# Expert rows summed in two chains of two, and weight products into buffers of their own

### What is the reference?

```python
xn = layernorm(x)
s = attention(xn)          # layer 0: softmax over keys, rope, causal; layer 1: linear attention
g = silu(experts(xn))      # a token goes to its 4 best experts, out = sum of 4 weighted expert rows
x = x + s * g
```

### Which lines change?

Layer 0's way back: a token tile's four rows are summed in two chains of two, one into `fsum` and one into the new `fsum2`, so that four chains run side by side in a sequence; DVE adds the two (`row_sums`, step 12) and raises the new semaphore `s_sum`, for which ACT's tanh waits instead of for the transfers. `fsum2` lies in `experts` where `wsgu` comes to lie, so SP waits for the last of these sums before it loads `wsgu` and what follows. The weight columns get a buffer for each of the 8 token tiles; DVE writes all eight before the first gate in layer 0, and six and two in layer 1, and waits for no product. In layer 0 TensorE's up product stands in front of the turn of the next tile, and the weight products come one step later, (0, 1, 2), (3, 4, 5), (6, 7).

```diff
--- before.py
+++ after.py
@@ -175,6 +175,7 @@
         bmat = til[:, 2048:3072].bitcast(fp16).rearrange("p (i k n) -> p i k n", i=NTT, k=TOPK)
         eqt = til[:, 3072:4096].bitcast(fp16).rearrange("p (i k n) -> p i k n", i=NTT, k=TOPK)
         fsum = rou[:, 0:2048].rearrange("p (t n) -> p t n", t=NTT)
+        fsum2 = big[:, 12288:14336].rearrange("p (t n) -> p t n", t=NTT)
         fours = [(rou, big)[n // 2][:, n % 2 * 1024:(n % 2 + 1) * 1024].rearrange("p (k n) -> p k n", k=TOPK) for n in range(4)]
 
         vst = rou[:, 2048:3072].rearrange("p (s t h d) -> p s t h d", s=2, t=2, h=HALF)
@@ -215,8 +216,8 @@
         wtile = sb("wtile", [P, NT1])
         stk = sb("stk", [P, 2, 2, SEQ])
         wbs = [a.bitcast(fp16).rearrange("p (k n) -> p k n", k=TOPK)
-               for a in (til[:, 4096:4480], til[:, 4480:4864], stk[:, 0, :, :].rearrange("p w t -> p (w t)")[:, 0:384],
-                         stk[:, 1, :, :].rearrange("p w t -> p (w t)")[:, 0:384])]
+               for a in [rou[:, 384 * n:384 * (n + 1)] for n in range(4)] + [til[:, 4096:4480], til[:, 4480:4864]]
+               + [stk[:, n, :, :].rearrange("p w t -> p (w t)")[:, 0:384] for n in range(2)]]
         mxs = sb("mxs", [P, 6, 2])
         ahead = sb("tables_ahead", [P, 1])
         rec = sb("rec", [P, 2, HALF])
@@ -300,6 +301,7 @@
             "attn_copied", "attn_turned_back", "recip_ready", "attn_ready", "attnT_done", "attnT_ready",
             "wo_done", "s_read", "half_tanh", "gated"))
         s_four = [sem(f"four_rows_{j}") for j in range(4)]
+        s_sum = sem("rows_summed")
         s_x1 = sem("x1_ready")
         s_x1n = sem("x1_stats")
         s_nmr = sem("shift_ready")
@@ -421,6 +423,7 @@
                 e = slice(c * 4, c * 4 + 4)
                 sp.dma_start(gu1_sb.rearrange("p (e n) -> p e n", e=E1)[:, e, :], gu1[:, e, :]).then_inc(s_w1, 16)
                 sp.dma_start(dn1_sb.rearrange("p (e n) -> p e n", e=E1)[:, e, :], dn1[:, e, :]).then_inc(s_w1, 16)
+            sp.wait_ge(s_sum, BATCH)
             sp.dma_start(wsgu_sb, wsgu).then_inc(s_tab1, 16)
             sp.dma_start(wsdn_sb, wsdn).then_inc(s_tab1, 16)
             sp.dma_start(wo1_sb, wo1).then_inc(s_tab1, 16)
@@ -498,12 +501,14 @@
             def gather_back(s):
 
                 for b in range(BATCH):
-                    for k in range(TOPK):
-                        for i in (2 * b, 2 * b + 1):
-                            ge(po, s_four[i % 4], 64 * (i // 4) + 16 * k)
-                            po.indirect_dma_start(fsum[:, i, :], None, ys_dram[s.n],
-                                                  bass.IndirectOffsetOnAxis(ap=slotu[s.n][:, i * TOPK + k:i * TOPK + k + 1], axis=0),
-                                                  compute_op=ALU.add if k >= 1 else ALU.bypass).then_inc(s_four[i % 4], 16)
+                    for r in range(2):
+                        for half, rows in ((0, fsum), (1, fsum2)):
+                            for i in (2 * b, 2 * b + 1):
+                                k = 2 * r + half
+                                ge(po, s_four[i % 2 * 2 + half], 32 * b + 16 * r)
+                                po.indirect_dma_start(rows[:, i, :], None, ys_dram[s.n],
+                                                      bass.IndirectOffsetOnAxis(ap=slotu[s.n][:, i * TOPK + k:i * TOPK + k + 1], axis=0),
+                                                      compute_op=ALU.add if r else ALU.bypass).then_inc(s_four[i % 2 * 2 + half], 16)
 
             def tiles_stored(s):
                 for j in range(4):
@@ -680,8 +685,7 @@
                 ac.activation(oTs[:, n % 2, :], ps[:, 7, 0:SEQ], ACT.Copy).then_inc(s_oTr, 1)
 
             def gate_tanh(b, j):
-                for i in (2 * b, 2 * b + 1):
-                    ac.wait_ge(s_four[i % 4], 64 * (b // 2 + 1))
+                ac.wait_ge(s_sum, b + 1)
                 ac.activation(ftanh, fsum[:, 2 * b:2 * b + 2, :], ACT.Tanh, scale=0.5).then_inc(s_fe, 1)
 
             run_pairs([(6, 8, values(1)), (-1, 2, stack), (13, 8, gate_tanh), (1, 1, probs(1)), (2, 1, probs_turned_act),
@@ -793,7 +797,7 @@
                     pe.wait_ge(s.wide_read, NTT)
                 pe.wait_ge(s.ab_ready, NTT + 2 + i)
                 for k in range(TOPK):
-                    mm = pe.matmul(ps[:, 7, D:D + 3 * s.NT], amat[:, i, k, :], wbs[i % 4][:, k, 0:3 * s.NT],
+                    mm = pe.matmul(ps[:, 7, D:D + 3 * s.NT], amat[:, i, k, :], wbs[i][:, k, 0:3 * s.NT],
                                    start=(i == 0 and k == 0), stop=(i == NTT - 1 and k == TOPK - 1))
                 mm.then_inc(s.rank_done, 1)
 
@@ -909,7 +913,7 @@
                     mm.then_inc(s.y_done, 1)
 
                 def weights(t, j):
-                    for i in ((0, 1, 2), (3, 4), (5, 6), (7,))[t] if t < 4 else ():
+                    for i in (((0, 1, 2), (3, 4, 5), (6, 7), ()), ((0, 1, 2), (3, 4), (5, 6), (7,)))[s.n][t] if t < 4 else ():
                         place_weights(s, i)
 
                 if s.n == 0:
@@ -917,7 +921,7 @@
                     for m in range(4):
                         mm = pe.matmul(ps[:, 3, m * NT0:(m + 1) * NT0], gub_bf[:, m * P:(m + 1) * P], selc[:, :], start=True, stop=True)
                     mm.then_inc(s.bcol_done, 1)
-                    run_tiles(s, [(0, 1, turn), (0, 1, weights), (1, 1, up), (0, 4, experts), (3, 1, down)])
+                    run_tiles(s, [(1, 1, up), (0, 1, turn), (0, 4, experts), (1, 1, weights), (3, 1, down)])
                 else:
                     run_tiles(s, [(0, 1, turn), (0, 1, weights), (1, 1, up), (0, 4, experts), (2, 1, turn_h), (3, 1, down)])
 
@@ -1233,15 +1237,13 @@
                 NT = s.NT
 
                 def weight_columns(i):
-                    if i >= 4:
-                        ve.wait_ge(s.rank_done, i)
-                    ve.tensor_tensor(wbs[i % 4][:, :, 0:3 * NT].rearrange("p k (a t) -> p k a t", a=3),
+                    ve.tensor_tensor(wbs[i][:, :, 0:3 * NT].rearrange("p k (a t) -> p k a t", a=3),
                                      eqt[:, i, :, 0:NT].unsqueeze(2).broadcast_to([P, TOPK, 3, NT]),
                                      wq[:, i * TOPK:(i + 1) * TOPK, :].unsqueeze(3).broadcast_to([P, TOPK, 3, NT]),
                                      ALU.mult).then_inc(s.ab_ready, 1)
 
                 def work(t, j):
-                    for i in ((0, 1, 2, 3), (4, 5), (6, 7))[t] if t < 3 else ():
+                    for i in ((range(NTT), ()), (range(6), (6, 7)))[s.n][t] if t < 2 else ():
                         weight_columns(i)
                     if t == 3:
                         ve.wait_ge(s.rank_done, 3 + NTT)
@@ -1354,6 +1356,13 @@
                 ve.tensor_tensor(ost.rearrange("p t (h d) -> p t h d", d=DH), o[:, :, :, 0:DH],
                                  rec[:, :, :].unsqueeze(3).broadcast_to([P, 2, HALF, DH]), ALU.mult).then_inc(s_on, 1)
 
+            def row_sums(b, j):
+
+                for c in range(4):
+                    ve.wait_ge(s_four[c], 32 * (b + 1))
+                rows = slice(2 * b, 2 * b + 2)
+                ve.tensor_tensor(fsum[:, rows, :], fsum[:, rows, :], fsum2[:, rows, :], ALU.add).then_inc(s_sum, 1)
+
             def gate0(b, j):
 
                 ve.wait_ge(s_fe, b + 1)
@@ -1378,7 +1387,7 @@
                                 xr[:, bass.ds(b * 2 + tt, 1), :].rearrange("p o n -> p (o n)")).then_inc(s_x1n, 1)
 
             run_pairs([(0, 1, smallest), (2, 1, probs_turned), (13, 8, gate0), (17, 8, row_stats), (13, 8, residual), (15, 8, add_residual),
-                       (7, 4, scale_rows)])
+                       (7, 4, scale_rows), (12, 8, row_sums)])
             ve.wait_ge(s_x1n, NTT)
             for i in range(NTT):
                 ins = ve.bn_aggr(mv[:, i, :], bnst[:, i, :])
```

### Where does the old version spend its time?

One profiled execution on the slowest core, in us unless ns is written; L12 is line 12 of the kernel. 1 busy time (PEld: TensorE's weight loads), 2 busy tenths in 40 slices (PEclk: granted clock), 3 DMA queues, 4 the chain that ended last, 5 costly groups with the idle time before them and its releaser, 6 DMA issues.

```text
span 515.6 us, 10386 instructions
## 1 busy us (share of the span) xinstructions
PE 447.9 (87%) x3068; PEld 351.5 (68%) x3068; DVE 353.5 (69%) x1194; ACT 257.1 (50%) x679; POOL 228.8 (44%) x222
## 2 busy tenths in 40 slices
PE   2986699999999997899997449779999998999886
PEld 1635599999999995667665225358888865566564
DVE  5693547888886664778895158976666654466897
ACT  2461133433343445899996125526666655733521
POOL 1603266666663300545545400066766753177700
PEclk9997889999999999899998959899999999999998
DMA  8705768888888961656855930035665599333301
GB/s 290 309 1 203 263 185 268 265 252 283 259 260 254 283 183 52 152 137 163 213 128 141 276 103 3 0 72 154 179 183 176 179 129 128 101 104 107 101 32 62
DMA packets 43173, 85.51 MB, mean 166 GB/s; under 512 B 6992, under 2 KB 28672, under 8 KB 42480
## 3 DMA queue, kind: packets, MB, share of 16 engines
q1 hardware_dynamic: 31312, 60.98, 36.0%
q0 software_dynamic: 10656, 22.82, 21.7%
q10 hardware_dynamic: 1152, 1.05, 0.6%
HBM read 67.25 MB, written 17.56 MB: 165 GB/s over the span
## 4 chain that ended last, share of the span: by engine, by line
PE 51%; DMA 23%; DVE 13%; issue 7%; POOL 4%; ACT 2%; SPq 0%; POOLq 0%; ACTq 0%; DVEq 0%
PE ps L873 15%; DMA rou<-sorted_rows,slotu 15%; PE ps L906 12%; PE ps L877 6%; DMA til<-xn_rows,gidx 6%; PE ps L858 4%; PE ps L1035 4%; PE ps L760 2%; POOL rou L504 2%; DMA wqkv<-in_wqkv 2%; PE ps L771 1%; POOL til L455 1%; PE ps L888 1%; DVE rou L1200 1%; PE ps L902 1%
## 5 line engine op out<-in xcount | busy, mean ns | idle before, releaser
L455 POOL DMA_INDIRECT til<-xn_rows,gidx x110 | 110.1, 1001 | 138.5 <-PE ps L858 71.5
L873 PE MATMUL ps<-til,experts 128*128 128x128 f32 x752 | 95.8, 282 | 0.0
L873 PEld LDWEIGHTS ps<-til,experts 128*128 128x128 f32 x752 | 91.5, 199 | 0.1
L906 PE MATMUL ps<-experts,til 128*128 (+1 forms) x314 | 88.6, 388 | 0.2
L504 POOL DMA_INDIRECT rou<-sorted_rows,slotu x32 | 45.0, 1408 | 69.7 <-DMA rou<-sorted_rows,slotu 41.7
L597 ACT ACTIVATE til<-ps 128x256 f32<-128x256 f32 x110 | 42.0, 382 | 51.7 <-PE ps L858 46.9
L603 ACT ACTIVATE til<-til 128x256 f32<-128x256 f32 x47 | 19.6, 417 | 89.4 <-DVE til L1263 89.4
L906 PEld LDWEIGHTS ps<-experts,til 128*128 128x128 f32 (+1 forms) x314 | 51.3, 191 | 9.8 <-issue 4.1
L858 PE MATMUL ps<-cst,til 128*128 128x128 f32 x220 | 43.7, 281 | 11.5 <-DMA til<-xn_rows,gidx 11.0
L620 ACT ACTIVATE til<-ps,wtile 128x256 f32<-128x256 f32 x110 | 51.4, 468 | 3.0 <-PE ps L906 2.5
L877 PE MATMUL ps<-experts,til 128*128 x252 | 52.5, 331 | 0.0
(11 more groups left out here) (197 smaller groups left out, 806.4 us busy)
## 6 DMA issues: line engine op xcount, KB each, us to landing
experts<-in_gu SPq DMA_DIRECT2D x47, 512.0 KB, 4.9
sorted_rows<-til SPq DMA_DIRECT2D x110, 128.0 KB, 3.7
experts<-in_gu SPq DMA_DIRECT2D x8, 768.0 KB, 4.9
experts<-in_dn SPq DMA_DIRECT2D x4, 1024.0 KB, 10.1
experts<-in_dn SPq DMA_DIRECT2D x8, 384.0 KB, 7.4
til<-xn_rows,gidx POOLq DMA_INDIRECT x110, 4.6
xr<-in_x SPq DMA_DIRECT2D x2, 512.0 KB, 4.0
xn_rows<-xn ACTq DMA_DIRECT2D x8, 128.0 KB, 5.7
```

Source lines behind the costliest of these rows:

```text
L455: po.indirect_dma_start(xg[:, t % 4, :], None, xn_dram[s.n], bass.IndirectOffsetOnAxis(ap=gidx[:, t:t + 1], axis=0))\
L873: mm = pe.matmul(ps[:, b0, m * P:(m + 1) * P], gw[:, j, k * w + m * P:k * w + (m + 1) * P], xgT[:, j % 2, k, :], start=(k == 0), stop=(k = ...
L906: mm = pe.matmul(ps[:, 6 + j % 2, 0:D], hT[0:s.FP, j % 2, k, :], dn[0:s.FP, bass.ds(e * (s.KF * D) + k * D, D)], start=(s.n == 1 and k == ...
```

### How fast was the old version?

| | us |
|---|---|
| median of 3 runs (510.48 to 514.44) | 514.26 |
| the profiled execution, its own time | 517.4 |
| its span in the profile | 515.6 |

### Did it help?

The edit saved 2.4% of the run time.

The kernel after takes 502.31 us (median of 10 runs, 498.77 to 504.36), the kernel before in the same comparison 514.35 (median of 10, 510.48 to 517.63). The ratio is 0.9762, 95% interval 0.9722 to 0.9801: 12.0 us by the medians, 10.2 to 14.3 by the interval. The forecast was 494.8, range 487 to 503. The direction held. The sum of 19.5 was 7.5 too large. The range held by 0.7 only, and the main case's own range, 489 to 500, did not. None of the rivals that it was widened for came in, so that it held is luck in part.

The account below looks back on a forecast made before the run. It took a mostly TensorE chain, with 15% in transfers fetching expert rows back, to bound the kernel. Savings of 4.7 + 13.1 + 1.7 = 19.5 us from the 514.26 median gave 494.8 us, range 487 to 503.

Parts of the forecast that it names:

- main case: The forecast's central outcome for the whole kernel, own range 489 to 500 us, chance 67%.
- what is late next: End of layer 0's attention: with both fetch stalls gone, TensorE's own last product is what is waited for.
- Head of layer zero: Layer 0's first expert tiles: earlier weights and gather, up product moved ahead of the turn, save 4.7 us (2.0 to 6.7).
- rows 4.25 later: Layer 0's head: tile 4's gathered rows land 4.25 us after issue, at 62.1 instead of 64.83.
- the head gives little: Rival, layer 0's head: up 3 uncovered or ACT's copy on the path, 0 to 1 instead of 4.7, 499; 14%.
- Fetch back: Layer 0's attention: four chains end the transfers in 54 to 71 us, both stalls go, saving 13.1 us (11 to 14.5).
- The product was over at 291.15: 8.8: End of attention: L1366 started at 299.95, 8.8 us after TensorE's last product; this wait was counted as saved.
- The four sums: DVE's new row sums in the attention: 0.68 us each, costing 0.5 us together (0 to 2.7).
- Head of layer one: Layer 1's first tiles: six weight columns first removes TensorE's 1.71 us wait, saving 1.7 us (0 to 1.9).
- Fetches keep their rate: Rival, fetch back: each transfer still takes 2.92 us, so only 5.9 us gained, 508.4; chance 10%.
- slower: Rival, fetch back: four adding transfers hold one another up, fetches take 108 us, kernel 523; chance 3%.
- more than forecast: Rival: TensorE's clock stays high at both heads and after the attention, 487 or less; chance 6%.

Follow-up runs that it names:

- b: Kernel after with the head edits undone: only the four-chain fetch back, its sums and SP's wait are new; 505.91 us, ratio 0.9852 to the kernel before.
- e: Kernel before with layer 0's fourth expert row left out: 24 transfers in chains of three, no sums on DVE; 506.89 us, ratio 0.9870.
- d: Kernel after with SP's five early loads (1.6 MB) issued together behind the twelfth expert tile; 502.51 us, ratio 0.9798 to the kernel before.
- i: Kernel after with the five early loads spread behind expert tiles 16 to 36, the largest cut in two; 497.72 us, ratio 0.9654 to the kernel before.
- j: Kernel after with the early loads spread as in i and the 22 spare products of g; 494.04 us, ratio 0.9574 to the kernel before.
- a: Kernel before with only the head changes of both layers (own buffers, columns, TensorE order), the fetch back left as it was; 506.34 us, ratio 0.9847.
- f: Kernel after with each of DVE's four row sums done four times, twelve extra instructions; 504.92 us, ratio 0.9819 to the kernel before.
- c: Kernel after with layer 0's up product put back behind the next tile's turn; 502.94 us, ratio 0.9787 to the kernel before.
- g: Kernel after with 22 unread spare TensorE products around the end of layer 0's attention; 497.14 us, ratio 0.9682 to the kernel before.
- l: Kernel after with layer 1's weight columns again in groups of four, two and two; 503.46 us, ratio 0.9765 to the kernel before.
- h: Kernel after with the early loads bunched as in d and the 22 spare products of g; 498.10 us, ratio 0.9707 to the kernel before.

### Why was the prediction right, and where it was wrong?

**The bound and the direction** were right: the fetch was behind the end of the attention, and without it TensorE's last product is ("what is late next").

**Head of layer zero, 4.7 (2.0 to 6.7): 3.0 measured.** The fold was forecast for 57.1 and ended at 56.99, the gather for 57.9 and came at 57.76. Over ten profiles with eight columns ahead the fold ends at 55.6 to 57.7, so a hit that close is luck in part. "The clock had fallen in the idle time ahead of 44.45" misreads the trace of before: the granted clock was 1.00 in 41 to 44.45 and 0.50 in 45.5 to 47.78. The sub-step that missed is "rows 4.25 later": 6.3. Tile 4's turn came 0.8 earlier instead of 2.7, and by the forecast's own sum 0.8 + 2.96 less 1.0 is 2.8. (By the forecast's own terms the upper bound is 5.7, not 6.7.) One pair of profiles is a rough measure: four with the old head (the two of before, `b`, `e`) have 155.1 to 156.0 for the stage, five with the new one and the loads in place 151.2 to 152.6, so the gain is 2.5 to 4.8. I had read 4.25 as the price of a gather, but it was that of one issued near the end of the burst; moved 2.8 forward, it landed in the burst. `d` (3.3 to landing), `i` and `j` show it. The cover of ACT's copy was put at 0.4 and is 0.39, so the rival "the head gives little" did not come in by that way.

The Trainium skill, "DMA: Bandwidth & Descriptors", Issuing engines are not separate DMA queues, says that transfers of SyncE and GpSimd end on the same 16 engines and interleave. The rows of 56 to 60 agree: share 1.01 and 1.06, and 380 and 418 GB/s, with POOL's gather late, 6.3 instead of `d`'s 3.3.

**Fetch back, 13.1 (11 to 14.5): 7.6 (4.9 to 10.3) by `b`.** This is the failed step. The wait to be removed was mis-sized (8.8 behind the last product and 4.1 inside), with its mechanism right: transfers over in about 57 us (54 to 71 forecast), both waits of ACT gone, SP's wait free (`wsgu` issued at 282.26), L1366's successor 13.7 earlier in the two profiles (18 forecast). Three things made it too large.
- The stall was read from one execution of 517.4, 3.1 above the median. The forecast took the stall at its full size and subtracted it from the median. In an execution of 509.05 the stage is only 4.2 longer than after the change, in the profiled one of 517.4 11.1; `b`'s 7.6 lies between. In the forecast's own terms: the 8.8 from the end of the last product to L1366 is 5.3 in the second profile (285.39 + 1.99 to 292.65) and 5.7 in that of `a`, which has the old fetch too and was taken near its median (507.02, median 506.34), and the 4.1 inside is nothing in either. What makes the transfers of one execution slower than those of another was not found.
- "The product was over at 291.15: 8.8" supposes that the product keeps its 1.99. In the profile after it takes 3.56, at a granted clock of 0.57 in 282.27 to 286.27: 1.6. That is so in most executions and not in all (1.99 in `d` and `f`), and `a`, with the old fetch, has 3.46; so how much of the 1.6 is due to the change is not shown.
- The clock was entered as a gain of 0.7 (0 to 1.5). No gain is seen, and behind the gate there is a loss: the routing of layer 1 takes 0.9 longer than before, at 0.50 in 290 to 295. (It is 39.6 to 39.9 in five of the seven profiles with the new fetch and no spare products, and 38.9 in the three of the old fetch with its four rows; `i` has 39.13 and `c` 37.82.) The clock is back to 2.4 GHz later: in 8 to 12 us behind the gate 0.97 was granted before, 0.78 after. `g` gets 4.1 to 5.2 back by keeping it up, more than the two, as the kernel before was at 0.50 there too, from 303.95 to 307.95. The work between 280 and 295 hangs on ACT, DVE and a few short products, and TensorE is idle between them with or without the fetch.

The four sums (0.5): `e` and `f` agree with the price. They took 0.68 each, one of them (228.17 to 228.85) beside POOL's issue of 227.11 to 228.65. The Trainium skill, "SBUF — State Buffer", Who interferes with whom, infers that such an add takes only the read side of the ports that VectorE shares with GpSimd, and that writing a transfer's descriptors needs the write side. The trace agrees: no sum was longer for the issue beside it, and the hold of 1.54 a sum did not come.

**Head of layer one, 1.7 (0 to 1.9):** the wait went. 1.67 by the two profiles of the forecast's kind, 0.05 against the second profile of the kernel before, 0.20 against `l`. In time not to be told from nothing.

**The rivals.** "Fetches keep their rate" fell at once: 1.8 us a transfer (57 by 32) instead of 2.92. So did "slower" (two figures of it are off: 310 is 10.1 later than 299.95, not 10.4, and it decides from 3.1, not 3.0). So did "more than forecast": the clock did not stay high behind the attention. The sum of the terms as measured, 3.0 + 7.6 + (0 to 1.7), is 10.6 to 12.3; the kernel gained 12.0.

### What carries over to other kernels?

Before a stall is subtracted, ask how large it is in a median execution. Here the waits for the fetch were 13.6, 7.8 and 5.9 us in three profiles, and the one slowest against its median had them largest. A transfer that is moved forward meets the traffic of its new place, so read its landing time from a stretch with the same loads in flight. Where a stall ends in a drain of short dependent steps, look at TensorE's clock in the drain, and try spare products if nothing else is there: here they gained 4.1, 4.7 and 4.1 us on three kernels (`g`, `h` and `j`, by ratios against the kernel after, `d` and `i`).

### What was not expected of the hardware?

- One kind of gather of 128 rows landed in 3.3 us (`d`) and in 6.3 (after) at the same place in the program, with 171 GB/s moving in 56 to 60 in the one, and 380 to 418 in the other.
- 22 products that nobody reads made the kernel 4 to 5 us faster: with them the granted clock was 1.00 in the first 12 us behind the last gate (`g`, `h`, `j`), and the routing there took 36.4 to 37.3 us instead of 37.8 to 39.9.
- The same last output product took 1.99 us in some executions and 3.16 to 3.78 in others, of kernels nearly alike in this stage (`d` and the kernel after).
- Two executions of the kernel before, 8.3 us apart, differed most in how long POOL waited for its own transfers: 41.7 and 29.3 us.
